# PSUM bank pairs claimed by age, doubled exponential buffers, and a new order of the steps in a six-stage decoder

### What is the reference?

```python
# stage 1: self attention, 16 heads of 8, with an inner residual and norm
x = x + pe[:, :S, :]
q, k, v = heads(x @ wq + bq), heads(x @ wk + bk), heads(x @ wv + bv)
attn = softmax(einsum('bhqd,bhkd->bhqk', q, k) / sqrt(8))
out = layernorm(merge(einsum('bhqk,bhkd->bhqd', attn, v)) @ wo + bo + x)
...
# stage 2: attention on ctx, 8 heads of 16, keys under mask fk
src_key, src_val = split(ctx @ W_src.T + b_src)
out = concat([x, attend(x @ W_tgt.T + b_tgt, src_key, src_val)]) @ W_out.T + b_out
...
# stage 3: 16 routed experts of width 32 (top 2) and 2 shared ones of width 64
out = sum_e comb[:, e] * ((silu(x @ wg[e]) * (x @ wu[e])) @ wd[e]) + shared
...
# stage 4: selective scan over 128 positions, 16 states for each of 128 channels
u, z = gelu(dwconv(x @ W_in)) halves
delta = softplus(dt @ W_dt + b_dt)
h = exp(delta * A) * h + delta * B * u ;  y = sum_n h * C + u * D
out = concat([y, z]) @ W_out
...
# stage 5: attention on ctx, 8 heads of 16, queries x, keys under mask ik
# stage 6: 8 experts of width 256, top 2
h1, h3 = x @ w1[e].T, x @ w3[e].T
out = sum_e expert_w[e] * ((silu(h1) * h3) @ w2[e].T)
```

### Which lines change?

The scores and the two halves of the transposed scores all claim one of three equal pairs of banks (slots 0 and 1 together, slot 4, slot 5), the one whose last claim is the oldest. The transposed scores are now two steps, eNa and eNb, each claimed, computed and turned into exponentials by itself, and each half has two buffers for the exponentials in place of one. The one-hot table that spreads a row over 128 columns is stored as 32 columns and broadcast in the matmul's operand instead of being stored 128 wide. PLAN is rewritten from end to end: group 1 falls further behind, so that its attention of stage 2 stands between the start of stage 4 of group 0 and its chunks, and its chunks stand beside stage 5 and the first blocks of stage 6 of group 0. The number of buffers for the transposed result of the attention stays at one. The first half of the old PLAN is left out below.

```diff
+NPROBS, NWEIGHED = 2, 1
...
-        sel32_b = sb("sel32_b", [128, 32, 128], bf16)
+        sel32_b = sb("sel32_b", [128, 32], bf16)
...
-        probs = [sb(f"probs{i}", [128, 2, 512]) for i in range(2)]
-        weighed_t = sb("weighed_t", [128, T])
+        probs = [[sb(f"probs{u}_{i}", [128, 2, 512]) for i in range(NPROBS)] for u in range(2)]
+        weighed_t = [sb(f"weighed_t{i}", [128, T]) for i in range(NWEIGHED)]
...
+        claimed = [0] * 6
+        nth, paired = {}, {}
+        PAIRS = [(0, 1), (4,), (5,)]
+
+        def pair_at(label):
+            return (psum[:, 0:2, :], slot[4], slot[5])[paired[label]]
+
+        def pair_full(label):
+
+            return full[PAIRS[paired[label]][0]], nth[label]
...
-        PLAN += item("norm", 2, 0) + item("w0 m1", 2, 1) + item("route", 3, 0) + item("t0 e1 w1", 2, 1)
-        PLAN += item("gate_rows 0 1 2 3 4", 3, 0) + item("t1", 2, 1) + item("finish project norm", 3, 0)
-        PLAN += item("project", 2, 1) + item("mamba_in", 4, 0) + item("norm", 2, 1) + item("route", 3, 1)
-        PLAN += item("mamba_dt", 4, 0) + item("gate_rows 0", 3, 1) + item("mamba_ln", 4, 0) + item("1", 3, 1)
-        PLAN += item("0", 4, 0) + item("2", 3, 1) + item("keys", 5, 0) + item("3", 3, 1) + item("1 2", 4, 0)
-        PLAN += item("4", 3, 1) + item("3 4", 4, 0) + item("project", 3, 1) + item("5", 4, 0)
-        PLAN += item("finish", 3, 1) + item("6", 4, 0) + item("norm", 3, 1) + item("7 finish", 4, 0)
-        PLAN += item("mamba_in", 4, 1) + item("project", 4, 0) + item("mamba_dt mamba_ln", 4, 1)
-        PLAN += item("norm", 4, 0) + item("0", 4, 1) + item("prepare s0a", 5, 0) + item("1 2", 4, 1)
-        PLAN += item("s0b", 5, 0) + item("3", 4, 1) + item("keys", 5, 1) + item("4 5", 4, 1)
-        PLAN += item("s1a", 5, 0) + item("6 7", 4, 1) + item("m0 s1b", 5, 0) + item("finish", 4, 1)
-        PLAN += item("e0 m1", 5, 0) + item("project", 4, 1) + item("w0 e1", 5, 0) + item("norm", 4, 1)
-        PLAN += item("prepare", 5, 1) + item("w1 t0", 5, 0) + item("s0a", 5, 1) + item("t1 project", 5, 0)
-        PLAN += item("s0b", 5, 1) + item("norm", 5, 0) + item("s1a m0 s1b", 5, 1) + item("route", 6, 0)
-        PLAN += item("e0 m1 w0", 5, 1) + item("gate_rows", 6, 0) + item("e1 t0", 5, 1) + item("0", 6, 0)
-        PLAN += item("w1", 5, 1) + item("1", 6, 0) + item("t1", 5, 1) + item("2 3 4", 6, 0)
-        PLAN += item("project", 5, 1) + item("5 6 7 8", 6, 0) + item("norm", 5, 1) + item("9 10", 6, 0)
-        PLAN += item("route", 6, 1) + item("11 12 13", 6, 0) + item("gate_rows", 6, 1)
-        PLAN += item("14 15 finish", 6, 0) + item("0 1 2 3 4 5 6 7", 6, 1) + item("project", 6, 0)
-        PLAN += item("8 9 10 11 12 13 14 15 finish", 6, 1) + item("norm", 6, 0) + item("project norm", 6, 1)
...
+        PLAN = item("prepare s0a s0b s1a m0 s1b s2a e0a m1 e0b", 1, 0) + item("prepare", 1, 1)
+        PLAN += item("s2b", 1, 0) + item("s0a", 1, 1) + item("e1a", 1, 0) + item("s0b", 1, 1)
+        PLAN += item("w0 m2 s3a e1b", 1, 0) + item("s1a", 1, 1) + item("t0 w1 s3b e2a e2b t1", 1, 0)
+        PLAN += item("s1b", 1, 1) + item("w2 m3", 1, 0) + item("s2a m0", 1, 1) + item("masks", 2, 0)
+        PLAN += item("e3a e3b", 1, 0) + item("m1 e0a s2b", 1, 1) + item("w3 t2", 1, 0) + item("e0b s3a", 1, 1)
+        PLAN += item("t3", 1, 0) + item("e1a s3b m2", 1, 1) + item("project", 1, 0)
+        PLAN += item("w0 e1b e2a m3 w1", 1, 1) + item("norm", 1, 0) + item("t0", 1, 1) + item("keys", 2, 0)
+        PLAN += item("e2b", 1, 1) + item("second_norm", 1, 0) + item("e3a t1 w2", 1, 1) + item("prepare", 2, 0)
+        PLAN += item("t2 e3b", 1, 1) + item("s0a", 2, 0) + item("taps", 4, 0) + item("s0b", 2, 0)
+        PLAN += item("w3", 1, 1) + item("s1a", 2, 0) + item("t3", 1, 1) + item("s1b m0", 2, 0)
+        PLAN += item("project", 1, 1) + item("e0a e0b m1 w0 e1a e1b", 2, 0) + item("norm", 1, 1)
+        PLAN += item("t0 w1 t1", 2, 0) + item("second_norm", 1, 1) + item("project", 2, 0)
+        PLAN += item("tables", 3, 0) + item("norm", 2, 0) + item("keys", 2, 1) + item("route", 3, 0)
+        PLAN += item("prepare", 2, 1) + item("gate_rows 0 1 2 3 4 finish project norm", 3, 0)
+        PLAN += item("s0a s0b", 2, 1) + item("mamba_in", 4, 0) + item("m0 s1a s1b", 2, 1)
+        PLAN += item("mamba_dt", 4, 0) + item("m1", 2, 1) + item("mamba_ln", 4, 0) + item("e0a", 2, 1)
+        PLAN += item("0", 4, 0) + item("e0b e1a", 2, 1) + item("1", 4, 0) + item("w0 e1b t0", 2, 1)
+        PLAN += item("2", 4, 0) + item("w1 t1", 2, 1) + item("3", 4, 0) + item("project", 2, 1)
+        PLAN += item("4", 4, 0) + item("norm", 2, 1) + item("5", 4, 0) + item("route", 3, 1) + item("6", 4, 0)
+        PLAN += item("gate_rows 0", 3, 1) + item("keys", 5, 0) + item("1", 3, 1) + item("7", 4, 0)
+        PLAN += item("2", 3, 1) + item("finish", 4, 0) + item("3", 3, 1) + item("project", 4, 0)
+        PLAN += item("4 finish", 3, 1) + item("norm", 4, 0) + item("project norm", 3, 1)
+        PLAN += item("prepare s0a s0b", 5, 0) + item("mamba_in", 4, 1) + item("m0 s1a s1b", 5, 0)
+        PLAN += item("mamba_dt", 4, 1) + item("e0a m1", 5, 0) + item("mamba_ln 0", 4, 1) + item("e0b w0", 5, 0)
+        PLAN += item("1", 4, 1) + item("e1a e1b t0", 5, 0) + item("keys", 5, 1) + item("2", 4, 1)
+        PLAN += item("w1 t1 project", 5, 0) + item("3", 4, 1) + item("norm", 5, 0) + item("4", 4, 1)
+        PLAN += item("route", 6, 0) + item("5", 4, 1) + item("gate_rows", 6, 0) + item("6", 4, 1)
+        PLAN += item("0 1", 6, 0) + item("7", 4, 1) + item("2 3", 6, 0) + item("finish", 4, 1)
+        PLAN += item("4", 6, 0) + item("project", 4, 1) + item("5", 6, 0) + item("norm", 4, 1)
+        PLAN += item("6", 6, 0) + item("prepare", 5, 1) + item("7", 6, 0) + item("s0a s0b s1a", 5, 1)
+        PLAN += item("8", 6, 0) + item("m0 s1b e0a e0b m1 e1a w0 e1b t0", 5, 1) + item("9", 6, 0)
+        PLAN += item("w1", 5, 1) + item("10", 6, 0) + item("t1 project", 5, 1) + item("11", 6, 0)
+        PLAN += item("norm", 5, 1) + item("12", 6, 0) + item("route", 6, 1) + item("13 14", 6, 0)
+        PLAN += item("gate_rows", 6, 1) + item("15 finish", 6, 0) + item("0 1 2 3", 6, 1)
+        PLAN += item("project", 6, 0) + item("4 5 6", 6, 1) + item("norm", 6, 0)
+        PLAN += item("7 8 9 10 11 12 13 14 15 finish project norm", 6, 1)
...
-        def previous(name, layer, g, b):
-
-            i = NTH[name][name, layer, g, b]
-            return only(name)[i - 1][1:] if i else None
+        def earlier_weigh(layer, g, b, by):
+
+            i = NTH["weigh"]["weigh", layer, g, b] - by
+            return only("weigh")[i][1:] if i >= 0 else None
+
+        def earlier_exp(layer, g, b, u, by):
+
+            i = NTH["scores_t", u]["scores_t", layer, g, 2 * b + u] - by
+            return [(l, g_, n // 2) for _, l, g_, n in only("scores_t") if n % 2 == u][i] if i >= 0 else None
+
+        def probs_of(layer, g, b, u):
+
+            return probs[u][NTH["scores_t", u]["scores_t", layer, g, 2 * b + u] % NPROBS]
+
+        def weighed_t_of(layer, g, b):
+            return weighed_t[NTH["weigh"]["weigh", layer, g, b] % NWEIGHED]
...
+                claimed[s] = max(claimed) + 1
...
+            def claim_pair(label, sem_, value):
+
+                p = min(range(3), key=lambda p: max(claimed[s] for s in PAIRS[p]))
+                for s in PAIRS[p]:
+                    claim(s, None, sem_, value)
+                filled[PAIRS[p][0]] += 1
+                nth[label], paired[label] = filled[PAIRS[p][0]], p
+                return pair_at(label)
...
-                dst = [claim(s, ("scores", layer, g, b, half, s), max_ready, max_rank(layer, g, b, half))
-                       for s in range(2)]
+                label = "scores", layer, g, b, half
+                dst = claim_pair(label, max_ready, max_rank(layer, g, b, half))
...
-                        if i == len(many) - 1:
-                            last.then_inc(full[s], 1)
+                last.then_inc(pair_full(label)[0], 1)
...
-            def scores_t(layer, g, b):
+            def scores_t(layer, g, b, u):
 
                 n = heads_in(layer, b)
                 if b == 0:
                     pe.wait_ge(k_ready[g], min(layer, 2))
                     pe.wait_ge(q_heads_ready[g], att_nth(layer))
                 pe.wait_ge(max_t_ready, max_t_rank(layer, g, b))
-                dst = [claim(4 + u, ("scores_t", layer, g, 2 * b + u), exp_ready, exp_rank(layer, g, b, u))
-                       for u in range(2)]
-                for r in range(NQ):
-                    mm(dst[r // 2][:, r % 2, :], ones_b[rows_of_quad(r), 0:128],
-                       max_t[g][rows_of_quad(r), b % 2, :, :].rearrange("p a b -> p (a b)"), start=True, stop=False)
+                label = "scores_t", layer, g, b, u
+                dst = claim_pair(label, exp_ready[u], exp_rank(layer, g, b, u))
+                for i in range(2):
+                    rows = rows_of_quad(2 * u + i)
```

(100 more changed lines are left out.)

### Where does the old version spend its time?

The page is one execution under the profiler, slowest core; times in us unless marked ns, Lnnn a source line. Parts: engine busy times, 40 slices in busy tenths (PEclk is TensorE's granted clock), DMA queues, the critical chain, the costliest instruction groups (busy, mean ns, idle before and its releaser), DMA issues.

```text
span 452.0 us, 4855 instructions
## 1 busy us (share of the span) xinstructions
PE 338.6 (75%) x1736; PEld 168.9 (37%) x1736; DVE 295.7 (65%) x606; ACT 148.2 (33%) x215; POOL 89.0 (20%) x77
## 2 busy tenths in 40 slices
PE   4678988978678968676437846267668999999992
PEld 2333454555455343322103321015444444434440
DVE  1565688567746563988897499997666455734534
ACT  1342244422334244564411482212405323322221
POOL 5300002205000010026464005595000000000000
PEclk9686899868885999696755955555956999999998
DMA  8910000010201000000000000000000000000001
GB/s 270 433 44 1 2 0 1 13 37 0 25 1 16 7 2 0 0 0 1 0 0 1 1 1 0 0 0 1 1 1 1 0 1 0 0 1 0 1 0 46
DMA packets 12583, 10.32 MB, mean 23 GB/s; under 512 B 8848, under 2 KB 11024, under 8 KB 12432
## 3 DMA queue, kind: packets, MB, share of 16 engines
q1 hardware_dynamic: 12560, 10.01, 6.9%
HBM read 9.49 MB, written 0.52 MB: 22 GB/s over the span
## 4 chain that ended last, share of the span: by engine, by line
PE 50%; DVE 30%; issue 12%; ACT 5%; POOL 1%; DMA 1%; POOLq 0%; DVEq 0%; SPq 0%; ACTq 0%
DVE k_heads L1004 7%; PE psum L450 7%; DVE neg_max L799 6%; PE psum L588 5%; PE psum L634 5%; PE psum L626 5%; PE psum L602 4%; PE psum L651 4%; DVE k_heads L999 3%; PE psum L401 3%; PE psum L476 3%; PE psum L408 3%; PE psum L499 3%; DVE x_tok L846 2%; DVE stats L834 1%
## 5 line engine op out<-in xcount | busy, mean ns | idle before, releaser
L1221 POOL TENSOR_TENSOR rstd<-var_eps,half 128x4 f32<-128x4 f32 x14 | 14.2, 1012 | 269.7 <-DVE var_eps L839 269.7
L799 DVE TENSOR_REDUCE neg_max<-psum 128x8 f32<-128x1024 f32 x32 | 39.1, 1223 | 28.3 <-PE psum L450 28.3
L672 PE MATMUL psum<-bc_parts,sel_b 96*128 96x512 bf16 x64 | 28.3, 546 | 38.6 <-DVE q_heads L1012 24.7
L1132 ACT ACTIVATE silu<-psum 128x512 f32<-128x512 f32 x42 | 25.1, 598 | 87.4 <-PE psum L634 62.6
L965 DVE TENSOR_TENSOR hidden<-silu,psum 128x512 f32<-128x512 f32 x32 | 22.0, 687 | 36.9 <-ACT silu L1132 36.9
L588 PE MATMUL psum<-hidden,pack_moe 128*128 128x512 f32 x84 | 44.0, 605 | 2.6 <-DVE hidden L945 1.4
L1004 DVE TENSOR_TENSOR_SCAN k_heads<-decay,k_heads 128x1024 f32<-128x1024 f32 x16 | 37.3, 2330 | 0.7 <-ACT decay L1174 0.2
L626 PE MATMUL psum<-x_t,pack_moe 128*128 128x512 f32 x64 | 33.0, 597 | 0.8 <-ACT probs L1113 0.8
L1174 ACT ACTIVATE decay<-att_t,neg_a 128x508 f32<-128x508 f32 x32 | 21.0, 711 | 32.7 <-DVE k_heads L1004 32.4
L1232 POOL TENSOR_TENSOR x_res<-x_res,h_tok 128x512 f32<-128x512 f32 x14 | 30.8, 2200 | 1.1
L672 PEld LDWEIGHTS psum<-bc_parts,sel_b 96*128 96x128 bf16 x64 | 4.7, 108 | 60.7 <-DVE q_heads L1012 34.3
(11 more groups left out here) (188 smaller groups left out, 623.7 us busy)
## 6 DMA issues: line engine op xcount, KB each, us to landing
pack_moe<-in_pack_moe SPq DMA_DIRECT2D x1, 3076.0 KB, 17.5
ctx_sb<-in_ctx_t SPq DMA_DIRECT2D x2, 512.0 KB, 9.3
pack_moe<-in_pack_moe SPq DMA_DIRECT2D x1, 968.0 KB, 10.2
rows_sb<-in_rows SPq DMA_DIRECT2D x1, 896.0 KB, 7.3
x_tok<-in_x SPq DMA_DIRECT2D x2, 256.0 KB, 3.4
decay<-in_ik_row SPq DMA_DIRECT2D x1, 512.0 KB, 8.3
v_space<-in_taps_row SPq DMA_DIRECT2D x1, 512.0 KB, 3.6
v_heads_x<-in_v_ctx SPq DMA_DIRECT2D x8, 64.0 KB, 3.0
```

The costliest lines, as they stand in the source:

```text
L672: last = mm(dst[:, i, :], sel32_b[0:96, kind * NSTATE + c * NS + i, :], bc_parts[g][:, :], start=True, stop=True)
L799: v.tensor_reduce(by_quad[:, 2 * half:2 * half + 2, 0:4], psum[:, 0:2, :].rearrange("p s (j k) -> p s j k", j=4), AX, ALU.max, negate=True ...
L1132: sc.activation(silu[n % 2][:, :], slot[4 + k % 2][:, 0, :], ACT.Silu).then_inc(silu_ready, 1)
```

### How long did it take before?

| | before |
|---|---|
| median of 3 runs | 454.19 us (454.17 to 455.37) |
| the profiled execution | 453.79 us, span 452.0 us |
| PE busy | 338.6 us (75%), 1736 instructions |
| DVE busy | 295.7 us (65%), 606 instructions |
| ACT busy | 148.2 us (33%), 215 instructions |
| POOL busy | 89.0 us (20%), 77 instructions |
| chain that ended last, by engine | PE 50%, DVE 30%, issue 12%, ACT 5% |
| mean granted clock | 0.815 |

### Did it help?

The kernel now needs 3.5% less time.

The kernel with the change took 438.52 us (median of 4, 438.22 to 439.13) beside 454.18 us (453.87 to 455.37) before: a ratio of 0.965, with a 95% interval of 0.963 to 0.967. The span, from the first to the last instruction of the profiled execution, fell from 452.0 to 436.7 us.

A forecast was written before the change was run, and what follows sets the result against it. Two stages were taken to decide: VectorE busy 66.5 of 80 us from 260 to 340 us, TensorE setting the pace from 380 us. The terms -22 + 13 - 5 = -14 us gave 440 us, range 425 to 458.

The forecast's parts named there:

- Banks: First 150 us: TensorE waits 14.9 us for maxima before writing scores; a third pair should save a third, 5 us.
- Work behind the chunks: From 380 us on: four expert blocks (12 us) and group 0's remaining stage 5 attention (10 us) leave, 22 us less.
- The net charge: Where chunks run: 25 us of extra VectorE work, less chunks starting 12 us earlier, about 13 us net.
- The rival of the prediction: Between chunks: VectorE work delays scan and TensorE; with none hidden and 14 us gained, 465 us; slower had chance 0.24.

### Why was the prediction right, and which of its terms were wrong?

**The main cause.** Most of the gain comes from the banks: three equal pairs of PSUM banks (the pool) that scores and transposed scores share by age, in place of one pair for the scores. With the old order of the steps kept and all the rest of the change in place, the kernel took 435.8 and 438.4 us on one chip and 436.9 to 439.3 us on another, where the whole change took 435.8 to 441.5 us and the kernel before 454.5 us and more. With the pairs fixed again in that kernel it took 451.1 us. So the pool alone is worth 12 to 14 us, and the split of the transposed scores into halves, the second exponential buffers and the small table some 4 us together (2 to 10 by the interval); the new order adds nothing to these times. In the trace of the old order with the pool the first scan of stage 4 starts 17.1 us earlier than before (177.6 against 194.7 us), and the lead is kept to the end: 18.0 us at the last product and in the span, 434.0 against 452.0 us.

**How the pool does it is half shown.** VectorE's wait for scores between 20 and 130 us was 24.3 us before and 9.6 us with the pool, but these two traces also differ in the clock that TensorE was granted in stage 1. Four traces of the old order beside each other, with the start of the 16th of VectorE's 32 reductions for the maxima of the scores:

| | granted clock, 30 to 50 us | VectorE's wait for scores, us | 16th reduction, us | first scan, us | span, us |
|---|---|---|---|---|---|
| before | 0.68 | 24.3 | 70.0 | 194.7 | 452.0 |
| halves and buffers, fixed pairs | 0.59 | 24.4 | 72.1 | 194.6 | 453.9 |
| the same with the pool | 0.50 | 19.0 | 70.3 | 190.2 | 446.5 |
| the same, another execution | 1.00 | 9.6 | 58.6 | 177.6 | 434.0 |

At a low clock the pool takes 5.4 us off the wait and 7.4 us off the span. The other 12.5 us of the fourth row came with the upper clock, and 11.7 of them are there by the 16th reduction of maxima. The traces show both that the engines take turns less (VectorE waited 22 times before, 19 and 15 times with the pool) and that stage 1 ran at the upper clock in the execution of the fourth row. That the first brings about the second is likely, since none of the six executions of the old order with fixed pairs came under 450.6 us and five of nine with the pool took 435.8 to 439.3 us, but no run holds the clock and changes the pairs.

**The time was forecast as 440 us and came out at 438.5 us, but that close hit is luck: the terms were mis-sized and made up for each other.** The forecast put 9 of its 14 us on the order of the steps, which brought nothing, and 5 us on the banks, which brought most. It had three terms: work taken from behind the chunks (-22 us), the net charge for it earlier (+13 us), and waits for banks (-5 us).

- *Banks, forecast at 5 us.* The step that was too small: it took TensorE's waits for the maxima (14.9 us from 20 to 150 us) and credited a third. Measured: 12 to 14 us for the pool, 18.0 us at the last product with halves and buffers. At a low clock the credit of 5 us is about right (5.4 us of wait, 7.4 us of span); what the forecast put at nothing is the clock of stage 1, which was 1.00 from 30 to 50 us in the trace with the span of 434.0 us and 0.68 before. VectorE's row, 28.3 us of idle time before the maxima, was the better sign of how much there was to win, because the two engines took turns on one pair: a reduction ended at 44.83 us, the next scores began at 44.98 us and the next reduction at 46.22 us, after 0.90 us of waiting.
- *Work behind the chunks, forecast at 22 us less.* Direction right, size too small: from the last scan to the last product of stage 6 it was 102.7 us in place of 136.2 us before, and of 135.3 us with the old order and the new pairs. So the order takes 32.6 us out. Four blocks alone, put back behind the chunks, lengthened this stretch by 16.6 us; the forecast had 12 us for them, three steps of 1.03 us for a block. (It called a step one matmul; the page's row lists 64 matmuls for 32 blocks, so a step is two, and 1.03 us is the price of the step.)
- *The net charge, forecast at 13 us.* This is where most was wrong. Against the old order with the same pairs the first scan starts 16.0 us earlier, near the 12 us forecast, but the stretch from first to last scan is 51.3 us longer, where 25 us of extra VectorE work were expected. The net is 35.3 us.

With the new pairs the last product comes 18.0 us earlier, and the order adds -16.0 + 51.3 - 32.6 = +2.7 us: together -15.3 us. The order, to which the prediction gave 9 of its 14 us, costs 2.7 us in the spans and nothing that the times can tell.

**Where the order's gain went.** The busy times from the first scan of group 0 to its last, from there to the first of group 1, and to the last of group 1, before:

```profile
194.70:242.10 47.40, 25.93 (x59) 8.27 (x59) 42.66 (x42) 15.94 (x22) 24.43 (x16) 0.70 0.00 1
242.10:266.90 24.80, 16.43 (x46) 7.48 (x46) 15.28 (x29) 11.63 (x14) 3.55 (x3) 0.78 0.00 1
266.90:305.40 38.50, 21.03 (x60) 6.25 (x59) 37.88 (x28) 11.03 (x17) 23.86 (x14) 0.50 0.00 0
```

And after:

```profile
161.60:217.90 56.30, 32.91 (x178) 16.34 (x174) 52.47 (x74) 20.08 (x30) 19.50 (x16) 0.69 0.05 5
217.90:263.10 45.20, 33.20 (x131) 15.66 (x133) 29.68 (x62) 17.06 (x23) 4.56 (x4) 0.87 0.00 1
263.10:323.70 60.60, 37.04 (x160) 15.60 (x157) 51.06 (x74) 18.20 (x29) 21.30 (x16) 0.53 0.00 0
```

The third figure after the length is what to read, VectorE's busy time: 42.66 of 47.4 us and 37.88 of 38.5 us before, where chunks run, so there is next to no room to hide anything beside them. The stretch has 133.2 us of VectorE's work in place of 95.8 us, which is 37.4 of the 51.4 us. The other 14 us are idleness, 28.9 us in place of 14.9 us: 0.9 us less in the first row, 6.0 us more in the middle one (15.5 in place of 9.5 us) and 8.9 us more in the last (9.5 in place of 0.6 us). The timeline of the new kernel shows the largest single wait, in the middle row:

```profile
239.72 9.53 PE L688 MATMUL psum<-padded,v_space 128*128 128x512 f32 x16 [0.68 <-ACT padded L1181]
249.09 0.27 PE L494 MATMUL psum<-pack_first,neg_max 128*128 128x128 f32 x1
...
249.50 0.69 DVE L855 TENSOR_TENSOR max_t<-psum,pack_first 128x512 bf16<-128x512 f32 x1 [8.67 <-PE psum L494]
```

VectorE has its maxima of stage 5 ready at 240.8 us and is idle for 8.67 us, because the list puts the transpose of the maxima (L494) behind the convolutions that open stage 4 of group 1 (L688, 9.5 us), and every engine walks this one list. By the Trainium skill ("PSUM — Partial Sum Buffer", section "Engine vs sequencer instructions") the queues of ScalarE and VectorE are strict FIFO and matmuls start in program order; the trace agrees, since the short transpose starts only as the convolutions end.

In the last row it is the moved expert blocks. VectorE around the last scan of the new kernel:

```profile
318.02 0.69 DVE L1002 TENSOR_TENSOR hidden<-silu,psum 128x512 f32<-128x512 f32 x1 [2.20 <-ACT silu L1169]
320.95 0.69 DVE L1002 TENSOR_TENSOR hidden<-silu,psum 128x512 f32<-128x512 f32 x1 [2.24 <-ACT silu L1169]
321.68 1.23 DVE L1036 TENSOR_TENSOR k_heads<-psum,x_pe 128x1024 f32<-128x1024 f32 x1
323.66 2.29 DVE L1041 TENSOR_TENSOR_SCAN k_heads<-decay,k_heads 128x1024 f32<-128x1024 f32 x1 [0.75 <-ACT decay L1211]
```

The products of the two blocks (L1002) stand in VectorE's queue ahead of the chunk and wait there for ScalarE's silu, which waits for TensorE; the decays of the chunk come late on ScalarE in turn. From the scan before to this one it is 12.6 us, and 4.7 us with the four blocks put back. The 7.9 us between them (7.7 us from the start of the kernel, as that trace was 0.2 us behind) are 2.7 us of VectorE's work and 5.2 us of these three waits, so a block beside the chunks costs more than its work on the full engine. Another 3.1 us in this row is VectorE waiting for the one-hot matmuls of two early chunks, which stand behind matmuls of the attention of stage 5.

**The rival of the prediction**, that VectorE's extra work delays the scans and TensorE behind them, was right as a mechanism. It did not turn the time, because the work behind the chunks fell by about as much and the pairs, halves and buffers paid 18 us besides.

**The parts of the order pay only beside each other.** Inside the new order, putting four blocks back cost 8.9 us, and putting the second group's stage 2 back ahead of the first experts cost 14 to 19 us. Yet the whole order is worth nothing against the old one. Such single moves measure a part in the company of the others; only the exchange of the whole list told what it was worth. The pool is the opposite: taking it away cost 12 to 14 us under the old order and 68 us under the new one. One thing may speak for the new order: its eight executions all stayed between 435.8 and 441.5 us, while with the old order and the new pairs four of nine took 448 to 449 us. That is too few to call it shown.

### What carries over to other kernels?

Where one engine fills a buffer and another empties it, read the idle time of both before that buffer, and look in the timeline whether they take turns on one pair of banks; a pool of pairs claimed by age shortens the turns without a new order (24.4 us of wait became 19.0 at a low clock and 9.6 at the upper one). Before an effect is read from two traces, compare the granted clock of the stage in both. When work is moved beside a stage whose fullest engine is busy nine tenths of the time, count its work there in full, and add the waits that it brings into that engine's queue (here 2.7 us of work and 5.2 us of waits). A change of many parts is taken apart by exchanging whole parts in both directions, since a single move undone shows only its worth among the others.

### What did the runs show of the hardware?

Two executions of one and the same kernel, the old order with the new pairs, had spans of 434.0 and 446.5 us. Their busy times from 20 to 60 us, the first execution:

```profile
20.00:60.00 40.00, 36.32 (x373) 17.82 (x371) 33.79 (x66) 18.41 (x23) 1.03 (x1) 0.98 0.10 41
```

The second:

```profile
20.00:60.00 40.00, 38.10 (x252) 16.54 (x251) 24.55 (x41) 12.88 (x16) 0.00 (x0) 0.66 0.10 40
```

TensorE is about as busy in both, but at a granted clock of 0.98 it finishes 373 matmuls and at 0.66 only 252, and the first scan starts at 177.6 and 190.2 us. From 30 to 50 us the one was granted 1.00 and the other 0.50. The same four matmuls of scores span 1.13 us at the upper level (2.4 GHz) and 2.08 us at the lower (1.2 GHz). Up to the first scores at 22 to 24 us the two executions run alike but for up to 1.6 us. By the 16th reduction of maxima, at 58.6 and 70.3 us, the second is 11.7 us behind; from the first scan to the last product the two take the same time within 0.2 us (246.0 and 245.9 us). So about 12.5 us of this kernel's time hang on the level that stage 1 is granted. The Trainium skill ("TensorE: Matmul & The Clock Gate", section "What's actually happening") says that the clock has just these two levels and follows how busy TensorE has been. The two durations agree with two levels; why one execution was granted the upper level in stage 1 and the other the lower, the traces don't show, for TensorE was busy 36.3 and 38.1 of the 40 us and the program is the same.

The new order was granted 1.00 from 30 to 70 us in both of its profiles. How much of the gain of the pool comes through the clock is open.
